# First stage of an eight-sequence AdaLN, routed-FFN kernel: one transfer queue, a new order of two engines, low parts moved from GpSimd to VectorE

## What was changed

The constants, vectors, mask weights and small tables move to SyncE's queue, each at a place in its order. ScalarE's and VectorE's orders in the first stage change: the neck of group 0 (`neck`, `neck_low`) comes ahead of the tokens and profiles of group 1. Two quarters of the first FFN's weights and the low parts of groups 0 and 1 (`normed_low`) move from GpSimd to VectorE. The router's bias enters as a matmul of a row of ones, and the last operation of `top_blocks` moves into ScalarE's copy. ScalarE's table for the square root is asked for at the start.

```diff
@@ sync
                 for b in range(2 * g, 2 * g + 2):
                     load_profile(sp, b)
+                if g == 0:
+                    sp.dma_start(con[:, :], consts).then_inc(con_in, 16)
+                if g == 1:
+                    sp.dma_start(vec[:, :], vecs).then_inc(vec_in, 16)
+                    sp.dma_start(mask_raw, mask_w.rearrange("r (c n) -> r c n", c=DC)).then_inc(mask_in, 16)
...
             load_weights(w_l0, 0, True)
+            sp.dma_start(ic[:, :], iconsts).then_inc(types_in, 16)
+            sp.dma_start(type_sb[:, :], types).then_inc(types_in, 16)
@@ scalar
-            act.dma_start(con[:, :], consts).then_inc(con_in, 16)
-            act.dma_start(vec[:, :], vecs).then_inc(vec_in, 16)
...
-                act.activation(block_x[0:BLOCKS, cols(g)], prep_banks(g)[1][0:BLOCKS, :], ACT.Copy).then_inc(block_x_done, 1)
-
+                act.activation(block_x[0:BLOCKS, cols(g)], prep_banks(g)[1][0:BLOCKS, :], ACT.Identity, scale=-1.0, bias=1.0)\
+                   .then_inc(block_x_done, 1)
+
+            act.wait_ge(root_set, 1)
+            act.activation(l0_max, l0_max, ACT.Sqrt).then_inc(root_set, 1)
             x_high(0)
             cond_w_high(0)
+            neck(0)
             x_high(1)
             cond_w_high(1)
-            act.wait_ge(con_in, 16)
-            act.activation(ident_r[:, :], ident, ACT.Sqrt)
-            neck(0)
+            neck(1)
             x_high(2)
-            neck(1)
+            squares(0)
             cond_w_high(2)
-            squares(0)
+            deviation(0)
             split_hi(0, 0, 0)
-            deviation(0)
-            split_hi(0, 0, 1)
             squares(1)
             normed(0)
+            deviation(1)
             split_hi(0, 0, 2)
-            deviation(1)
-            split_hi(0, 0, 3)
+            split_hi(0, 0, 1)
             normed(1)
             blocks_off(0)
-            act.activation(ident_r[:, :], ident, ACT.Copy).then_inc(ident_done, 1)
+            split_hi(0, 0, 3)
@@ vector
-                by_token = [P, GT, BLOCKS]
-                link(dve.tensor_tensor(l0_logits, A[:, GT:GT + GT * BLOCKS].rearrange("p (t e) -> p t e", e=BLOCKS),
-                                       vec[:, V_RBIAS:V_RBIAS + BLOCKS].unsqueeze(1).to_broadcast(by_token), ALU.add))
-                link(dve.tensor_reduce(l0_max, l0_logits, AX_X, ALU.max))
+                logits = A[:, GT:GT + GT * BLOCKS].rearrange("p (t e) -> p t e", e=BLOCKS)
+                link(dve.tensor_reduce(l0_max, logits, AX_X, ALU.max))
...
-                link(dve.tensor_reduce(blocked, is_top, AX_X, ALU.add))
-                dve.tensor_scalar(blocked, blocked, -1.0, 1.0, ALU.mult, ALU.add).then_inc(blocked_done, 1)
+                dve.tensor_reduce(chosen, is_top, AX_X, ALU.add).then_inc(blocked_done, 1)
+
+            def normed_low(g):
+
+                dve.wait_ge(xn_hi_done, g + 1)
+                dve.tensor_tensor(act_lo[:, :, cols(g)], Y[:, :, cols(g)], act_hi[:, :, cols(g)].bitcast(F32),
+                                  ALU.subtract).then_inc(xn_lo_done, 1)

             x_low(0)
             cond_w_low(0)
+            neck_low(0)
             x_low(1)
             cond_w_low(1)
-            neck_low(0)
-            x_low(2)
             conditioned(0)
             neck_low(1)
             centred(0)
-            cond_w_low(2)
+            x_low(2)
             conditioned(1)
             inverse(0)
-            split_lo(0, 0, 0)
+            cond_w_low(2)
             centred(1)
             normed(0)
-            split_lo(0, 0, 1)
+            split_lo(0, 0, 0)
             inverse(1)
-            dve.wait_ge(vec_in, 16)
+            normed_low(0)
+            dve.wait_ge(root_set, 2)
             top_blocks(0)
             normed(1)
+            split_lo(0, 0, 2)
+            split_lo(0, 0, 1)
+            normed_low(1)
+            split_lo(0, 0, 3)
@@ gpsimd
-            pool.dma_start(mask_raw, mask_w.rearrange("r (c n) -> r c n", c=DC)).then_inc(mask_in, 16)
-            pool.dma_start(ic[:, :], iconsts).then_inc(types_in, 16)
-            pool.dma_start(type_sb[:, :], types).then_inc(types_in, 16)
...
-            normed_low(0)
-            split_set(0, 0)
-            for g in range(1, GROUPS):
+            for g in range(2, GROUPS):
                 normed_low(g)
@@ tensor
             def prep_router(g):
                 A = prep_banks(g)[0]
+                pe.matmul(A[:, GT:GT + GT * BLOCKS], ones_w[0:1, :], vec[0:1, V_RBIAS_ROW:V_RBIAS_ROW + GT * BLOCKS],
+                          start=True, stop=False, skip_group_check=True)
...
             l0_up(0, 0)
+            prep_off(0)
             l0_up(0, 1)
             prep_router(1)
-            prep_off(0)
```

More of the change, by code:

```diff
@@ L60 @@
 V_ROUTER, V_RBIAS, V_B2, V_GW2, V_WR, V_GV = 0, 32, 48, 50, 58, 74
-V_COLS = V_GV + TYPES * EXPERTS1
+V_RBIAS_ROW = V_GV + TYPES * EXPERTS1
+V_COLS = V_RBIAS_ROW + GROUP // P * BLOCKS
 ROUTED = CHOICES * SUBS
@@ L144, in program @@
         is_top = take(GT * BLOCKS * TOPK_BLOCKS).rearrange("p (t e k) -> p t e k", e=BLOCKS, k=TOPK_BLOCKS)
-        blocked, l0_logits = take(GT, BLOCKS), take(GT, BLOCKS)
+        chosen, l0_logits = take(GT, BLOCKS), take(GT, BLOCKS)
         l0_top, l0_index = take(GT, 8), take(GT, 8).bitcast(U32)
@@ L161, in program @@
         cond_w_hi_done, cond_w_lo_done = sem("cond_w_hi_done"), sem("cond_w_lo_done")
-        block_w_done, block_x_set = sem("block_w_done"), sem("block_x_set")
+        block_w_done, block_x_set, root_set = sem("block_w_done"), sem("block_x_set"), sem("root_set")
         z_ready, z_relu_done, z_hi_done, z_lo_done = sem("z_ready"), sem("z_relu_done"), sem("z_hi_done"), sem("z_lo_done")
@@ L447, in _ @@
                         blocks_off(1)
+                        act.activation(ident_r[:, :], ident, ACT.Copy).then_inc(ident_done, 1)
                     if t == 3:
@@ L605, in hidden @@
                                          h_hi[:, u % RING, :].bitcast(F32), ALU.max, ALU.subtract).then_inc(lo, 1)
-            nc.vector.memset(block_x[:, :], 1.0).then_inc(block_x_set, 1)
+            dve.memset(l0_max, 1.0).then_inc(root_set, 1)
+            dve.memset(block_x[:, :], 1.0).then_inc(block_x_set, 1)
             def x_low(g):
@@ L664, in top_blocks @@
                     dve.wait_ge(off_ready, g)
-                by_token = [P, GT, BLOCKS]
-                link(dve.tensor_tensor(l0_logits, A[:, GT:GT + GT * BLOCKS].rearrange("p (t e) -> p t e", e=BLOCKS),
-                                       vec[:, V_RBIAS:V_RBIAS + BLOCKS].unsqueeze(1).to_broadcast(by_token), ALU.add))
-                link(dve.tensor_reduce(l0_max, l0_logits, AX_X, ALU.max))
+                logits = A[:, GT:GT + GT * BLOCKS].rearrange("p (t e) -> p t e", e=BLOCKS)
+                link(dve.tensor_reduce(l0_max, logits, AX_X, ALU.max))
                 for i in range(GT):
-                    last = dve.tensor_scalar(l0_logits[:, i, :], l0_logits[:, i, :], l0_max[:, i:i + 1], EXP_UNDERFLOW,
+                    last = dve.tensor_scalar(l0_logits[:, i, :], logits[:, i, :], l0_max[:, i:i + 1], EXP_UNDERFLOW,
                                              ALU.subtract, ALU.max)
@@ L1192, in prep_router @@
                         last = pe.matmul(A[:, GT + i * BLOCKS:GT + (i + 1) * BLOCKS], Y[:, c, bass.ds(g * GROUP + i * P, P)],
-                                         vec[:, V_ROUTER + c * BLOCKS:V_ROUTER + (c + 1) * BLOCKS], start=(c == 0), stop=(c == DC - 1))
+                                         vec[:, V_ROUTER + c * BLOCKS:V_ROUTER + (c + 1) * BLOCKS], start=False, stop=(c == DC - 1),
+                                         skip_group_check=True)
                 last.then_inc(router_ready, 1)
@@ L1199, in prep_off @@
                 for i in range(GT):
-                    last = pe.transpose(B[0:BLOCKS, i * P:(i + 1) * P], blocked[:, i, :], ident)
+                    last = pe.transpose(B[0:BLOCKS, i * P:(i + 1) * P], chosen[:, i, :], ident)
                 last.then_inc(off_ready, 1)
@@ L1561, in lay_out @@
     vec[:, V_RBIAS:V_RBIAS + BLOCKS] = i["L0_ffn_router_b"]
+    vec[:, V_RBIAS_ROW:V_RBIAS_ROW + GROUP // P * BLOCKS] = np.tile(i["L0_ffn_router_b"], GROUP // P)
     vec[:, V_B2:V_B2 + DC] = i["L0_ffn_b2"].reshape(DC, P).T
```

## The program it belongs to

```python
def reference(x, ids, types, ...):                      # x: 8 x 256 x 256, float32
    # AdaLN: the weights of each of the 8 sequences are picked by its profile id
    z = relu(x @ down_w[ids] + down_b[ids])              # 256 -> 128
    y = x + z @ up_w[ids] + up_b[ids]
    n = (y - mean(y)) * rsqrt(var(y) + 1e-5) * ln_g[ids] + ln_b[ids]
    # FFN 256 -> 1024 -> 256, of whose 16 hidden blocks each token keeps the 4 likeliest
    idx = top_k(softmax(n @ router_w.T + router_b), 4)
    h = relu(where(block in idx, n @ w1.T + b1, 0))
    x = x + h @ w2.T + b2
    # layer 1: 3 shared and 2 selected FFNs for each sequence, gated, then a top-2 of 8 mixture of experts
    return x + moe(gated_experts(x))
```

## Where the time went without the edit

| | before |
|---|---|
| time, median of 3 (lowest, highest) | 993.91 us (992.61, 994.34) |
| profiled execution: its own time, its span | 997.61 us, 995.8 us |
| TensorE (PE) busy, share of the span | 917.4 us, 92% |
| PE busy from 0 to 10, 10 to 20, 20 to 30, 30 to 40 us | 0.00, 2.93, 4.35, 7.28 us |
| PE busy from 40 to 50, 50 to 60, 60 to 70, 70 to 80 us | 9.30, 6.30, 5.18, 9.70 us |
| PE busy from 80 to 130 us | 50.00 us |
| VectorE (DVE), ScalarE (ACT), GpSimd (POOL) busy | 539.5, 489.5, 248.0 us |

### Profiler output for the unedited kernel

The page is one execution under the profiler, slowest core; times in us unless marked ns, Lnnn a source line. Parts: engine busy times, 40 slices in busy tenths (PEclk is TensorE's granted clock), DMA queues, the critical chain, the costliest instruction groups (busy, mean ns, idle before and its releaser), DMA issues.

```text
span 995.8 us, 16019 instructions
## 1 busy us (share of the span) xinstructions
PE 917.4 (92%) x6006; PEld 836.2 (84%) x6006; DVE 539.5 (54%) x933; ACT 489.5 (49%) x795; POOL 248.0 (25%) x142
## 2 busy tenths in 40 slices
PE   1869999899999999999999999991799999999995
PEld 1647877788888888889999999991699999999995
DVE  2654544532232225225467667654677777777772
ACT  3413332432243224224455555531688888888882
POOL 1430000303001000001113333323144444445543
PEclk9859999999999999999999999995699999999998
DMA  8210000697906002003455665514578898888872
GB/s 251 62 57 1 1 1 1 186 242 199 244 1 212 0 0 85 1 0 92 145 168 179 175 176 177 162 44 140 180 217 230 231 232 233 232 227 230 236 178 32
DMA packets 56836, 135.90 MB, mean 136 GB/s; under 512 B 10017, under 2 KB 27057, under 8 KB 56786
## 3 DMA queue, kind: packets, MB, share of 16 engines
q1 hardware_dynamic: 42242, 106.75, 36.0%
q0 software_dynamic: 13984, 27.86, 12.7%
q10 hardware_dynamic: 560, 0.60, 0.2%
HBM read 105.39 MB, written 29.79 MB: 136 GB/s over the span
## 4 chain that ended last, share of the span: by engine, by line
PE 85%; DVE 5%; DMA 5%; ACT 2%; issue 1%; POOL 1%; SPq 1%; POOLq 0%; ACTq 0%; DVEq 0%
PE bank L1127 26%; PE bank L1129 26%; PE bank L1128 26%; DMA big<-routed_x 1%; DMA big<-in_cond_w 1%; PE bank L1478 1%; PE bank L1192 1%; DMA out<-big 1%; PE bank L1244 1%; PE bank L1415 1%; PE bank L1166 1%; DMA routed_x<-rows,small 1%; PE bank L1324 1%; PE bank L1396 1%; DVE big L670 1%
## 5 line engine op out<-in xcount | busy, mean ns | idle before, releaser
L1127 PE MATMUL bank<-act_hi,w_hi 128*128 128x256 f32 (+2 forms) x912 | 296.4, 325 | 27.1 <-DVE act_lo L623 11.9
L1128 PE MATMUL bank<-act_lo,w_hi 128*128 128x256 f32 (+2 forms) x912 | 289.9, 318 | 0.0
L1129 PE MATMUL bank<-act_hi,w_lo 128*128 128x256 f32 (+2 forms) x912 | 289.9, 318 | 0.0
L604 DVE SCALAR_TENSOR_TENSOR h_lo<-bank,h_hi 128x512 fp32r<-128x512 f32 x192 | 132.5, 691 | 287.5 <-ACT h_hi L355 287.4
L355 ACT ACTIVATE h_hi<-bank 128x512 fp32r<-128x512 f32 x192 | 114.4, 598 | 333.7 <-PE bank L1129 266.0
L1127 PEld LDWEIGHTS bank<-act_hi,w_hi 128*128 128x128 f32 x912 | 178.2, 195 | 39.1 <-DVE act_lo L623 13.0
L1128 PEld LDWEIGHTS bank<-act_lo,w_hi 128*128 128x128 f32 x912 | 178.5, 196 | 10.2
L1129 PEld LDWEIGHTS bank<-act_hi,w_lo 128*128 128x128 f32 x912 | 178.2, 195 | 10.5
L1127 PE MATMUL bank<-h_hi,w_hi 128*128 128x512 f32 (+1 forms) x512 | 178.8, 349 | 2.7 <-DVE h_lo L604 2.7
L1129 PE MATMUL bank<-h_hi,w_lo 128*128 128x512 f32 (+1 forms) x512 | 172.6, 337 | 0.0
L1128 PE MATMUL bank<-h_lo,w_hi 128*128 128x512 f32 (+1 forms) x512 | 172.5, 337 | 0.0
(11 more groups left out here) (162 smaller groups left out, 961.6 us busy)
## 6 DMA issues: line engine op xcount, KB each, us to landing
raw<-in_w_moe SPq DMA_DIRECT2D x92, 512.0 KB, 4.7
raw<-in_w_ex SPq DMA_DIRECT2D x64, 512.0 KB, 4.1
routed_x<-rows POOLq DMA_DIRECT2D x2, 8385.0 KB, 43.4
raw<-in_w_sh SPq DMA_DIRECT2D x12, 512.0 KB, 4.3
big<-routed_x SPq DMA_DIRECT2D x22, 258.0 KB, 3.8
big<-in_moe_b SPq DMA_DIRECT2D x23, 128.0 KB, 5.2
big<-in_cond_w SPq DMA_DIRECT2D x8, 260.0 KB, 5.7
big<-in_xT SPq DMA_DIRECT2D x4, 512.0 KB, 14.8
```

What stands on the lines that cost most here:

```text
L604: dve.scalar_tensor_tensor(h_lo[:, u % RING, :], bank[u % RING][:, :], 0.0, h_hi[:, u % RING, :].bitcast(F32), ALU.max, ALU.subtract).then ...
L1127: pe.matmul(out, a_hi, b_hi, start=start, stop=False, skip_group_check=True)
L1128: pe.matmul(out, a_hi, b_lo, start=False, stop=False, skip_group_check=True)
L1129: return pe.matmul(out, a_lo, b_hi, start=False, stop=stop, skip_group_check=True)
```

## Forecast, written ahead of the run

The prediction took the first 71 us, a chain of waits among ScalarE, VectorE, TensorE and transfers, as what the change shortens; 7 + 4 + 0.8 - 1.2 - 1, called near 10.5 us, gave 983.5 us, 8 times in 10 between 978.5 and 988.5.

## On the chip

Run time stayed within half a per cent, down by 0.37%.

| | before | changed |
|---|---|---|
| median of 20 runs (lowest, highest) | 993.81 us (987.84, 999.18) | 989.27 us (986.47, 991.58) |
| ratio of the times, 95% interval | | 0.9963 (0.9950 to 0.9976) |
| profiled execution: its own time, its span | 997.61 us, 995.8 us | 988.24 us, 986.4 us |

The kernel became faster by 0.37%, some 4 us.

The account below looks back on a forecast made before the run.

Parts of the forecast that it names:

- The kernel ends when its first FFN gets going, plus a fixed amount of work: Whole kernel: from about 71 us TensorE is hardly ever idle, so the change shortens only the first 71 us.
- With the neck ahead, the second product starts near 16.6 us, and group 1's profiles land earlier: First stage, neck of group 0: second product on TensorE near 16.6 us instead of 25.65, about 9 us earlier.
- 7 of these 9 us are kept: First stage: 7 us of the neck's lead counted, as group 0's mean still stands behind group 1's first product.
- the way to the other side: SyncE's queue: mask holds group 2's tokens, ScalarE sticks until about 40 us, time about 997 us; slower given 0.06.
- The choice of blocks gains 4 us: Group 0's choice on VectorE: four subtractions take 4.69 us beside GpSimd's low parts, 0.65 without; 4 us gained.
- 7 + 4 + 0.8 - 1.2 - 1: Neck 7, choice 4, dropped choice operations 0.8, less VectorE's added subtractions 1.2 and GpSimd's mask work 1 us.

## Afterwards

### Why the prediction missed: one transfer that takes back half the gain or more

The forecast was 983.5 us, within 978.5 to 988.5; the measured time is 989.27 us, faster than before, but by some 4 us and not by 10. The main cause is one transfer: the mask weights, 97 rows, were put into SyncE's queue ahead of group 2's tokens and made ScalarE stand 8.31 us before those tokens. With this transfer cut in two, at the same place of the queue, the kernel took 980.75 us.

- "The kernel ends when its first FFN gets going, plus a fixed amount of work": this held. In eight traced executions the time less the start of the FFN's third unit was 923.9 to 927.5 us, while that start went from 53.69 to 70.97 us.
- "With the neck ahead, the second product starts near 16.6 us, and group 1's profiles land earlier": this happened. The product started at 15.04 us instead of 25.65, and ScalarE took the profiles at 15.12 us instead of 20.80.
- "7 of these 9 us are kept": this is the step that failed. Only 3.1 us were left when the variance of group 0 started (32.49 us instead of 35.62), and 3.0 us when the choice of blocks of group 0 started (47.65 instead of 50.65). The mask kept SyncE's next issue for 9.24 us, and from 12 to 18 us only 26 to 46 GB/s moved. The forecast had named this as the way to the other side and counted nothing for it in its sum: the tokens came at 30.4 us and not at 40, so the change stayed faster, but much of its gain went.
- The sum also had nothing for TensorE's clock. While ScalarE stood, TensorE had no work for 7.90 us; its granted clock fell from 1.00 to 0.50 (2.4 to 1.2 GHz), and the variance of group 0 took 3.57 us. It took 1.95 us at 1.00 where the tokens came in time, with the mask cut and with the transfers as before.
- That this transfer is the cause was shown by cutting it. With the mask's transfer cut into 96 rows and one, at the same place of the queue, the kernel took 980.75 us, 0.9890 of before (interval 0.9857 to 0.9922), against 0.9963 (0.9950 to 0.9976) for the change. With all transfers back where they were and the rest of the change kept it took 984.58 us, 0.9923 of before (0.9892 to 0.9953). So the rest of the change brings 0.77%, and the new place of the transfers takes some 0.40% back, a difference just at the edge of the two intervals. Whether the new place with the mask cut is better than the old one is not shown: the intervals of 0.9890 and 0.9923 overlap, and the cut mask was not run in its old queue.
- The Trainium skill has the rule behind it, in "DMA: Bandwidth & Descriptors", section "Why a DMA increments its semaphore by 16 and not by 1": a transfer is dealt to the largest number of engines up to 16 that divides the slowest dimension on both sides, which for 97 rows is one, and for 96 is 16. The traces agree: 26 GB/s and a busy share of 0.07 of the 16 engines in the slices that the mask had to itself, and the mask landed by 15.33 us instead of 29.33 once it was cut.
- The neck's order by itself is worth nothing that could be measured: in the kernel before, with only the neck moved, the time was 991.57 us against 991.32. The second product was early (16.94 us), but VectorE's next operation stood behind group 2's tokens until 26.79 us. With all the new orders and the transfers as before, that operation started at 22.68 us. Which further piece of the new orders the gain needs was not run.
- "The choice of blocks gains 4 us": its four subtractions fell from 4.69 to 0.66 us, but 4.69 was a long case. Other executions with GpSimd beside them showed 2.37 and 3.50 us, so the term was 1.7 to 4.0 us. The reason given, that GpSimd's low parts no longer run beside them, was not needed to keep them short. With the low parts put back on GpSimd, the four subtractions of group 1 lay wholly inside one of them and still took 0.66 us; the change had also made them read the router's result where TensorE leaves it, instead of a copy. That kernel took 990.75 us, 0.9983 of before, an interval that overlaps the change's own.
- The terms were also added wrongly: 7 + 4 + 0.8 - 1.2 - 1 is 9.6 and not near 10.5 us. With 9.6 the forecast would have been near 984.3 us, still some 5 us too low.
- The base was long as well. The execution that was read took 997.61 us where the median of 20 is 993.81, and another trace of the same kernel had its third unit at 65.65 us and not at 70.97. In a second trace of the changed kernel it started at 64.57 us, so that pair is 1.1 us apart and the first pair 9.8. A saving that is read from a long execution overstates what the median gives.

### What to carry to other kernels

Before a transfer moves into a shared queue, look at its row count and at the rate that it got in the trace of before: here a slow one in front of others made them late, and cutting 97 rows into 96 and 1 was worth 7 us. When an engine's order is loosened at one place, follow the result to its next reader and see what that one stands behind; the neck alone moved a product by 8 us and the time by nothing that could be measured. When a wait leaves TensorE without work, what runs after it may run at the lower clock: here that cost 1.6 us in one product. And take the first stage from more than one execution, or set the execution's own time against the median, before its durations go into a sum.

### What the runs showed of the hardware

A transfer that moves slowly does not only arrive late itself: SyncE took 9.24 us to issue the next one, against 0.59 us with the cut mask, so everything behind it in the queue came later too. In the kernel before the same mask, on GpSimd's queue, took 31.2 us to land, and group 2's tokens on SyncE's queue still came at 25 us: beside it, not behind it. SyncE's queue was not free of long issues there either: its four issues of the first FFN's weights took 10.80 us, against 1.86 us with the mask cut in SyncE's queue. What makes an issue wait is not shown.

One and the same TensorE product, the variance of group 0, took 1.95 us at a granted clock of 1.00 (2.4 GHz) and 3.57 us at 0.50 (1.2 GHz). It ran at 0.50 in the three executions with the uncut mask in SyncE's queue, in which TensorE had waited some 8 us for ScalarE just before it, and at 1.00 with the mask cut and with the transfers as before. Not every wait ended so: in the first trace of before, 11.30 us without work were followed by a granted clock of 1.00.

The same four VectorE operations on 128x16 elements took 4.69, 2.37 and 3.50 us beside GpSimd's low parts and 0.65 us without. In each of the three executions the four ended 0.3 to 0.5 us after GpSimd's pair of low parts (which ended at 55.03, 51.83 and 51.49 us), so what they cost depended on how late they met it. Two executions of one kernel, with 4.69 and 2.37 us, differed by 5.3 us in the first stage, of which this is 2.3 us. The Trainium skill says, in "SBUF — State Buffer", section "SBUF: two separate sides", that VectorE and GpSimd share a pair of ports, which an instruction of GpSimd, or one of certain kinds of VectorE, holds for its whole length while the other engine waits. The three ends agree with that, but no run here isolates the ports. With TensorE's bank of the router's result as their source, the four took 0.66 us wholly beside a low part of GpSimd, in one execution.
